# An eight-core transformer block: the first fetches in another order, bias rows as full-height products, and new instruction orders

## The diff under test

1. The first fetches go c, `mod_first`, x of batch 0, q and k weights, gate and up piece 0; before, they went c, gate and up piece 0, `mod_first`, q and k weights, x. What follows is as before.
2. Every product of a bias row takes all 128 partitions of `sel` and `rows` (low parts now at partition 64). `bias_qk` is gone, and each tile of `project_qk` ends with its own full product in all batches; `project_o` has one 256-column bias product a tile, four a batch, where it had two of 512 columns. `side_rows` and its semaphore are gone.
3. All lists but SyncE's are laid out anew. In the first part of TensorE's, `set_v` and `set_bv` come after the four tiles of `project_qk` of batch 0 instead of between them; in VectorE's, batch 0's `stats` come ahead of the first weight piece. The number of `idle` steps stays 12.

The diff, the lists cut to their beginnings:

```diff
-        w_fit:0:0 stats:0:0 w_fit:0:1 w_fill:0:0 set_rows project_qk:0:0 project_qk:0:1 w_fit:0:2 project_qk:0:2
-        shift:0:0 project_qk:0:3 shift:0:1 shift:0:2 shift:0:3 w_fill:0:1 w_fit:0:3 stats:1:0 w_fill:0:2 y_stats:0:0
...
+        stats:0:0 w_fit:0:0 w_fill:0:0 set_rows project_qk:0:0 w_fit:0:1 project_qk:0:1 w_fit:0:2 project_qk:0:2
+        project_qk:0:3 shift:0:0 shift:0:1 shift:0:2 shift:0:3 w_fit:0:3 w_fill:0:1 stats:1:0 y_stats:0:0 w_fill:0:2
...
-        set_c w_size:0:0 stats_join:0:0 norm:0:0 norm:0:1 norm:0:2 set_qk norm:0:3 turn_h:0:0 w_size:0:1 set_rows
-        project_qk:0:0 project_qk:0:1 split_rows project_qk:0:2 set_v project_qk:0:3 spread_g:0:0 w_turn:0:0
-        w_size:0:2 spread_r:0:0 fold_v:0:0 turn_r:0:0 side_rows stats_join:1:0 w_size:0:3 norm:1:0 norm:1:1
...
+        set_c stats_join:0:0 norm:0:0 norm:0:1 norm:0:2 norm:0:3 set_qk w_size:0:0 turn_h:0:0 set_rows project_qk:0:0
+        project_qk:0:1 split_rows project_qk:0:2 project_qk:0:3 w_size:0:1 w_size:0:2 set_v spread_g:0:0 fold_v:0:0
+        spread_r:0:0 turn_r:0:0 w_turn:0:0 w_size:0:3 spread_ln:0:0 stats_join:1:0 y_join:0:0 norm:1:0 norm:1:1
...
-        w_max:0:0 set_c w_scale:0:0 w_invert:0:0 w_step:0:0 stats:0:0 stats_means:0:0 w_max:0:1 w_scale:0:1 set_sa
-        w_invert:0:1 w_grid:0:0 set_qk turn_h:0:0 w_max:0:2 set_qk_row split_qk_row split_qk_row_low w_step:0:1
-        set_gates w_scale:0:2 set_rows project_qk:0:0 w_invert:0:2 project_qk:0:1 set_v split_rows project_qk:0:2
-        sum_heads:0:1 set_bv project_qk:0:3 w_max:0:3 states:0:0 sum_heads:0:3 guard_qk:0:0 invert_qk:0:0 w_scale:0:3
...
+        set_c stats:0:0 stats_means:0:0 w_max:0:0 w_scale:0:0 w_invert:0:0 set_sa w_max:0:1 set_qk w_scale:0:1
+        w_step:0:0 w_grid:0:0 turn_h:0:0 set_qk_row split_qk_row split_qk_row_low set_gates set_rows project_qk:0:0
+        w_max:0:2 w_invert:0:1 w_scale:0:2 project_qk:0:1 w_max:0:3 w_invert:0:2 split_rows sum_heads:0:1
+        project_qk:0:2 set_v project_qk:0:3 w_step:0:1 set_bv states:0:0 w_scale:0:3 sum_heads:0:3 guard_qk:0:0
+        fold_v:0:0 invert_qk:0:0 w_step:0:2 fold_v_low:0:0 w_grid:0:1 w_invert:0:3 w_grid:0:2 w_turn:0:0 attend:0:0
...
-        set_c set_qk turn_h:0:0 set_qk_row set_rows project_qk:0:0 project_qk:0:1 set_v project_qk:0:2 project_qk:0:3
-        set_bv spread_g:0:0 w_turn:0:0 states:0:0 idle:0:0 idle:0:1 idle:0:2 idle:0:3 fold_v:0:0 idle:0:4 turn_r:0:0
-        idle:0:5 attend:0:0 attend:0:1 idle:0:6 idle:0:7 idle:0:8 project_o:0:0 project_o:0:1 spread_ln:0:0
-        project_o:0:2 project_o:0:3 idle:0:9 idle:0:10 turn_h:1:0 idle:0:11 w_turn:0:1 w_turn:0:2 bias_qk:1:0
-        project_qk:1:0 bias_qk:1:1 project_qk:1:1 project_qk:1:2 project_qk:1:3 w_turn:0:3 states:1:0 spread_g:1:0
-        w_turn:0:4 fold_v:1:0 turn_tail:-:0.0 w_turn:0:5 turn_r:1:0 gate_up:0:0.0 attend:1:0 attend:1:1 gate_up:0:0.1
-        project_o:1:0 project_o:1:1 turn_tail:-:0.1 spread_ln:1:0 project_o:1:2 project_o:1:3 turn_h:2:0 gate_up:0:1.0
...
+        set_c set_qk turn_h:0:0 set_qk_row set_rows project_qk:0:0 project_qk:0:1 idle:0:0 project_qk:0:2
+        project_qk:0:3 idle:0:1 idle:0:2 set_v idle:0:3 set_bv states:0:0 spread_g:0:0 idle:0:4 fold_v:0:0 w_turn:0:0
+        idle:0:5 idle:0:6 turn_r:0:0 idle:0:7 attend:0:0 attend:0:1 idle:0:8 idle:0:9 project_o:0:0 project_o:0:1
+        spread_ln:0:0 project_o:0:2 project_o:0:3 turn_h:1:0 idle:0:10 idle:0:11 w_turn:0:1 w_turn:0:2 project_qk:1:0
+        project_qk:1:1 project_qk:1:2 project_qk:1:3 w_turn:0:3 spread_g:1:0 states:1:0 w_turn:0:4 fold_v:1:0
+        turn_r:1:0 attend:1:0 turn_tail:-:0.0 attend:1:1 gate_up:0:0.0 project_o:1:0 project_o:1:1 turn_tail:-:0.1
+        gate_up:0:0.1 spread_ln:1:0 project_o:1:2 project_o:1:3 turn_h:2:0 gate_up:0:1.0 w_turn:0:5 gate_up:0:1.1
...
@@ -175,8 +174,7 @@
 
 
     R_QK, R_YB, R_G, R_LN, R_END = 0, 2 * D, 3 * D, 5 * D, 8 * D
-    LO_ROW = 32
-    SIDE = 64
+    LO_ROW = 64
 
     x_v = x.rearrange("b (p t) d -> b p t d", t=T)
@@ -463,10 +461,10 @@
 
 
             fetch("c", c_in[:], c_cols)
+            fetch("mod_first", m_first[:], mod_first)
+            sp.dma_start(x_in[:], x_v[0]).then_inc(S["x_loaded"], 16)
+            fetch("qk", qk_w[:], qk_pack)
             fetch_gate_up(0)
-            fetch("mod_first", m_first[:], mod_first)
-            fetch("qk", qk_w[:], qk_pack)
-            sp.dma_start(x_in[:], x_v[0]).then_inc(S["x_loaded"], 16)
             fetch("vec_cols", v_cols[:], vec_cols)
             fetch("vec_rows", v_rows[:], vec_rows)
             fetch_gate_up(1)
@@ -771,13 +769,6 @@
                     reached(act, "rT_mm", b, KC, n)
                     act.activation(rT[:, n], tr_bank[n][:], ACT.Copy).then_inc(S["rT_ready"], 1)
@@ -771,13 +769,6 @@
                     reached(act, "rT_mm", b, KC, n)
                     act.activation(rT[:, n], tr_bank[n][:], ACT.Copy).then_inc(S["rT_ready"], 1)
 
-            def side_rows(*_):
-
-                act.wait_ge(U["qk_row_lo_ready"], 1)
-                act.wait_ge(U["rows_lo_ready"], 1)
-                act.activation(sel[SIDE:P], sel[0:SIDE], ACT.Copy).then_inc(U["rows_side_ready"], 1)
-                act.activation(rows[SIDE:P, 0:R_G], rows[0:SIDE, 0:R_G], ACT.Copy).then_inc(U["rows_side_ready"], 1)
-
             def fold_v(b, _):
 
                 reached(act, "wvs_mm", b, 1, 0)
@@ -866,7 +857,7 @@
                                ACT.Copy).then_inc(S["hqT_ready"], 1)
@@ -1392,7 +1379,7 @@
                 reached(pe, "f_ready", b, T, 2)
                 if b == 0:
                     pe.wait_ge(U["rows_lo_ready"], 1)
-                pe.matmul(tr_bank[0][:], sel[half(0), b], rows[half(0), R_G:R_G + 2 * D], start=True, stop=True).then_inc(S["g_mm"], 1)
+                pe.matmul(tr_bank[0][:], sel[:, b], rows[:, R_G:R_G + 2 * D], start=True, stop=True).then_inc(S["g_mm"], 1)
 
             def turn_h(b, _):
 
@@ -1406,33 +1393,25 @@
                         last = pe.transpose(tr_bank[k][:, t * P:(t + 1) * P], xn[:, t, k * P:(k + 1) * P], ident[:])
                 last.then_inc(S["hT_mm"], 1)
 
-            def bias_qk(b, first):
-
-                reached(pe, "x1_ready", b, T, 2 * first + 1, T)
-                reached(pe, "hT_hi_ready", b, KC, KC - 1)
-                reached(pe, "hT_lo_ready", b, KC, KC - 1)
-                for n in range(2):
-                    pe.matmul(qk_banks[first + 2 * n][:], sel[half(n), b], rows[half(n), R_QK:R_QK + 2 * D],
-                              start=True, stop=False)
-
             def project_qk(b, t):
 
                 reached(pe, "hT_hi_ready", b, KC, KC - 1)
                 reached(pe, "hT_lo_ready", b, KC, KC - 1)
                 if b == 0 and t == 0:
                     pe.wait_ge(U["wqk_lo_ready"], KC)
+                if t < 2:
+
+                    reached(pe, "x1_ready", b, T, 2 * t + 1, T)
                 tile = slice(t * P, (t + 1) * P)
                 pairs = []
                 for k in range(KC):
                     pairs += three(hT, wqk, (slice(None), k, tile), (slice(None), k))
                 for n, (a, w) in enumerate(pairs):
-                    last = pe.matmul(qk_banks[t][:], a, w, start=b == 0 and n == 0, stop=b > 0 and n == len(pairs) - 1)
-                if b == 0:
-                    if t == 0:
-                        pe.wait_ge(U["qk_row_lo_ready"], 1)
-                    last = pe.matmul(qk_banks[t][:], sel[half(0), b], rows[half(0), R_QK:R_QK + 2 * D], start=False,
-                                     stop=True)
-                last.then_inc(S["qk_mm"], 1)
+                    pe.matmul(qk_banks[t][:], a, w, start=n == 0, stop=False)
+                if b == 0 and t == 0:
+                    pe.wait_ge(U["qk_row_lo_ready"], 1)
+                pe.matmul(qk_banks[t][:], sel[:, b], rows[:, R_QK:R_QK + 2 * D], start=False,
+                          stop=True).then_inc(S["qk_mm"], 1)
 
             def states(b, _):
 
@@ -1489,27 +1468,22 @@
                     reached(pe, "bvs_ready", b, 1, 0)
                     reached(pe, "wvs_lo_ready", b, 1, 0)
                     reached(pe, "o_ready", b, KC, KC - 1)
-                    pe.wait_ge(U["rows_side_ready"], 2)
-                    for n in range(2):
-                        pe.matmul(qk_bank[n][:], sel[half(n), b],
-                                  rows[half(n), R_YB:R_YB + D].unsqueeze(1).broadcast_to([SIDE, 2, D]),
-                                  start=True, stop=True)
                 y = qk_bank[t // 2][:, t % 2 * D:(t % 2 + 1) * D]
                 tile = slice(t * P, (t + 1) * P)
+                pe.matmul(y, sel[:, b], rows[:, R_YB:R_YB + D], start=True, stop=False)
                 for k in range(KC):
                     for part in hT:
                         pe.matmul(y[:, k * P:(k + 1) * P], part[:, k, tile], identr[:], start=False, stop=False,
                                   skip_group_check=True)
                 for n in range(KC):
```

(112 more changed lines are left out.)

78 lines of the change are left out of this document (2 added, 76 removed).

## What the kernel has to compute

```python
mod = (silu(c) @ wmod).reshape(B, 6, 1, 256)          # sa, ca, ga, sb, cb, gb
h = layernorm(x) * (1 + ca) + sa
q = elu((h @ Wq + bq) @ Wq2 + bq2) + 1                # 16 heads of 16; k and v likewise, v without elu
out = (v @ (k.T @ q)) / ((q * k).sum() + 1e-6)        # per head
y = h + (out @ Wo + bo)
x = x + ga * (gamma * layernorm(y) + beta)
h = layernorm(x) * (1 + cb) + sb
gate, up = fp4(h) @ fp4(w_gate).T, fp4(h) @ fp4(w_up).T
x = x + gb * (fp4(silu(gate) * up) @ fp4(w_down).T)
```

## Baseline

| | before |
|---|---|
| time, median of 3 runs | 252.9 us (251.94 to 254.03) |
| the profiled execution's own time | 252.15 us |
| span of the slowest core | 250.4 us (cores: 247.8 to 250.4) |
| busy PE / DVE / POOL / ACT | 236.2 / 202.0 / 156.5 / 136.0 us |
| DVE busy of 10 us, at 0, 10, 20, 30, 40, 50 us | 2.15 / 6.14 / 7.45 / 8.83 / 9.50 / 9.68 |
| granted TensorE clock in the same stretches | 0.91 / 0.75 / 0.83 / 1.00 / 1.00 / 1.00 |
| VectorE's wait for gate and up piece 0, from the start | 6.99 us |
| PE busy of 20 us, at 60, 80, 100, 120, 140, 160, 180, 200 us | 18.41 / 19.91 / 19.43 / 20.00 / 20.00 / 20.00 / 18.34 / 19.80 |
| PE busy, 235 to 251 us | 11.53 |

### One profiled run, no edit

How to read it: one execution, slowest core, us unless ns; L and a number is a source line. 1 busy time by engine, 2 the same in 40 slices (tenths; PEclk the granted TensorE clock), 3 DMA queues, 4 the chain that set the end, 5 groups by cost and what they waited for, 6 DMA issues and landing times. The chain is left out here.

```text
span 250.4 us, 5070 instructions; the slowest of 8 cores (247.8 to 250.4 us)
## 1 busy us (share of the span) xinstructions
PE 236.2 (94%) x1686; PEld 201.5 (80%) x1686; DVE 202.0 (81%) x453; ACT 136.0 (54%) x267; POOL 156.5 (62%) x181
## 2 busy tenths in 40 slices
PE   7697999999989999999999999999998899999984
PEld 7683468878678887889889888899897799889973
DVE  0377889999957999789998989788898888885871
ACT  2126356665686777966467683564437365425331
POOL 7417156858885848975962775474848866562360
PEclk9687999999999999999999999999999999999999
DMA  5998000200002000002000002000000010002002
GB/s 113 305 307 297 1 0 4 84 5 0 3 0 84 4 0 0 3 3 86 0 3 0 1 0 88 3 0 1 3 0 1 31 55 0 0 0 86 3 1 86
DMA packets 3491, 10.40 MB, mean 42 GB/s; under 512 B 644, under 2 KB 900, under 8 KB 3208
## 3 DMA queue, kind: packets, MB, share of 16 engines
q1 hardware_dynamic: 3464, 10.06, 12.7%
HBM read 7.96 MB, written 2.10 MB: 40 GB/s over the span
## 5 line engine op out<-in xcount | busy, mean ns | idle before, releaser
L1253 PE MATMUL bank<-wgu_hi,tailT_hi 128*128 128x352 f32 x128 | 43.9, 343 | 0.8 <-ACT tailT_hi L844 0.7
L645 POOL TENSOR_TENSOR hq<-hq_t,hq_ds 128x704 f32<-128x704 f32 (+1 forms) x17 | 23.3, 1375 | 30.1 <-DVE hq_t L1223 30.1
L1253 PE MATMUL bank<-wgu_lo,tailT_hi 128*128 128x352 f32 x128 | 41.2, 322 | 0.0
L1253 PE MATMUL bank<-wgu_hi,tailT_lo 128*128 128x352 f32 x128 | 41.2, 322 | 0.0
L1582 PE MATMUL bank<-wdn,hqT 128*128 128x256 f32 x128 | 30.2, 379 | 0.0
L852 ACT ACTIVATE sg<-bank 128x352 f32<-128x352 f32 x32 | 14.8, 464 | 24.9 <-PE bank L1253 24.7
L636 POOL TENSOR_TENSOR hq_v<-hh,hq_r 128x704 f32<-128x704 f32 (+1 forms) x17 | 22.3, 1317 | 7.0 <-DVE hq_r L1209 6.9
L1582 PEld LDWEIGHTS bank<-wdn,hqT 128*128 128x128 f32 x128 | 23.7, 190 | 2.8
L1253 PEld LDWEIGHTS bank<-wgu_hi,tailT_hi 128*128 128x128 f32 x128 | 24.0, 188 | 2.1 <-ACT tailT_hi L844 1.0
L1253 PEld LDWEIGHTS bank<-wgu_lo,tailT_hi 128*128 128x128 f32 x128 | 24.0, 188 | 0.4
L1253 PEld LDWEIGHTS bank<-wgu_hi,tailT_lo 128*128 128x128 f32 x128 | 24.0, 188 | 0.0
(11 more groups left out here) (194 smaller groups left out, 648.3 us busy)
## 6 DMA issues: line engine op xcount, KB each, us to landing
x_in<-in_x SPq DMA_DIRECT2D x4, 512.0 KB, 3.5
out<-y_out SPq DMA_DIRECT2D x7, 256.0 KB, 2.3
gu_x<-in_gate_up_raw SPq DMA_DIRECT2D x2, 512.0 KB, 8.9
qk_w<-in_qk_pack SPq DMA_DIRECT2D x1, 1024.0 KB, 10.1
...
```

What stands on the lines that cost most here:

```text
L645: pool.tensor_tensor(blocks(hq[:, t % 2, c]), blocks(hq_g[:, c]), spread(hq_ds[:, t % 2, g]), ALU.mult).then_inc(S["hq_ready"], 1)
L1253: last = pe.matmul(out_, a, w, start=n == 0, stop=n == len(pairs) - 1)
```

## Timing with the edit

Change in run time: -1.4%.

| | before | after |
|---|---|---|
| time, median | 252.62 us (251.94 to 254.03, 4 runs) | 248.71 us (248.11 to 249.20, 4 runs) |
| ratio after / before | | 0.9859, 95% interval 0.9827 to 0.9891 |
| profiled execution's own time | 252.15 us | 249.20 us |
| span of the slowest core | 250.4 us | 247.5 us (cores: 244.8 to 247.5) |
| busy PE / DVE / POOL / ACT | 236.2 / 202.0 / 156.5 / 136.0 us | 231.6 / 200.2 / 156.6 / 134.9 us |

The kernel became 1.4% faster, 3.9 us; 249.9 us had been forecast.

What follows compares the result with a forecast made beforehand. TensorE was taken to bound the kernel from about 60 us on. From 252.9 us, 2 us over the three later batches and 1 us net from the start came off, giving 249.9 us, range 246.0 to 254.5.

Steps and rivals of the forecast that it cites:

- That TensorE bounds the kernel: Whole kernel: TensorE bounds it from about 60 us on, busy 18.3 to 20 of every 20 us until 220.
- That a 64-partition bias product costs more than its columns: Inside tiles: a half-height bias product takes 0.42 us to the next start, a 512-column product 0.23; neighbours start 0.1 late.
- The first batch's tiles: Batch 0: a full product ending each of 4 tiles saves about 0.35 us, 1.4 us in all.
- The three later batches: Later batches: full bias products save about 0.6 us a batch, 2 us over three, nearly all on the path.
- 0.15 us for each of two q/k pairs a batch: Later batches: a pair costs 0.43 us plus 0.2 at its sides, two full products 0.46; 0.15 saved, twice a batch.
- The gate and layer-norm rows: Bias rows of gate and layer norm in the later batches: full products save perhaps 0.1 us each.
- The start's net gain of 1 us: Start, batch 0: chain runs 2 us earlier, less some loss to later weight work; 1 us net.
- the wait on x: Start: x lands late and TensorE waits 1.0 us for the normalised x; that wait goes.
- the value weights moved behind the tiles: Batch 0: value weights come behind the tiles; counted within the chain running 2 us earlier, without its own size.
- late weight work: Start: first weight piece arrives microseconds later; its 3 us fall in VectorE gaps, some gain lost up to 60 us.
- The strongest way to a slower time: Weight work past 40 us delays first gate and up products, net 4 us: 256 us; slower by over 1%: 0.13.

## Looking back

### Why the prediction came out right in sum, and which terms were wrong

The main cause of the measured gain of 3.9 us (252.62 to 248.71) is the height of the bias products on TensorE. With full-height bias products as the only change, the kernel took 248.9 us against 251.71 on the same chip, 0.9875 times, and the whole change 0.9859 times. With the new fetch order and lists but the old half-height products it was 1.0107 times the kernel before; about 1.2 us of that kernel's time is a copy on ScalarE that its list put in the way.

- **That TensorE bounds the kernel** held. It is busy 94% of the span before and after, and 4.6 us less in all (236.2 to 231.6), with 8 matmuls more.
- **That a 64-partition bias product costs more than its columns** held, and was shown by itself: with full products everywhere but the 16 of q/k at 64 partitions, in the lists of before, the time went from 0.9875 to 1.0096 times the kernel before. A change of height takes 0.39 us there and back: the weight load that otherwise runs under the product ahead of it (27.51 us, its product at 27.74) starts only together with its own product (both at 28.24), and so does the one behind. The Trainium skill, page "TensorEngine Tiling (Array Packing)", section "Key Properties", says that changing the tiling mode, and not just the tile, drains TensorE. By that rule a product of another height between full ones costs a gap on either side; the trace agrees, with steps of 0.32, 0.43 and 0.33 us where products of one height are 0.23 us apart.
- **The first batch's tiles, forecast at 1.4 us saved**, gave it: with full-height products as the only change the stretch of the four tiles went from 10.33 to 8.94 us, and up to the states product 1.3 us were gained.
- **The three later batches, forecast at 2 us**, was the term of the wrong size: with full-height products as the only change they gave about 1 us. The step that failed was 0.15 us for each of two q/k pairs a batch, 0.9 us in all. The q/k tiles of the three batches together took 0.04 us less (6.66, 8.04 and 6.71 us before; 6.54, 7.86 and 6.97 after), or 0.3 us with the gap ahead of their first product. Only a pair between full products costs the 0.15 us (1.08 us from the product ahead to the second behind, where two full ones make it 0.92). The first pair of a batch follows transposes: there the pair and the first product behind it took 0.44 and 0.34 us, and without the pair that product takes 0.31 and two full bias products 0.46, as much. In batch 3 both pairs stood in a row and were cheaper than full products: 0.67 us and 0.33 for the product behind, against 0.31 and 0.92. The gate and layer-norm rows, forecast at 0.9 us for the three batches, came out near that: 0.09 us for each gate row, and the output stage, with its bias products and the layer-norm rows, went from 6.90, 7.50 and 11.95 us to 6.53, 7.12 and 11.98.
- **The start's net gain of 1 us** was summed from a chain 2 us earlier (the tiles, the wait on x, the value weights moved behind the tiles) less a loss for late weight work. Beyond the tiles, fetches and lists together gave nothing that can be measured: 0.9872 and 0.9859 times for the whole change in two comparisons, 0.9875 for the bias products alone. The first q/k tile did start 2.0 us earlier than with the bias products alone (23.3 against 25.3 us). What failed was the step by which the late weight work falls into gaps of VectorE and costs only some of the gain: VectorE made the last q and k features of batch 0 at the same moment in both kernels (35.98 and 36.01 us on the slowest core of each), though their tile was 3.2 us earlier in the change. The states product of batch 0 was then 0.6 us earlier, and the attention of batch 0 was 0.7 us later, with TensorE waiting 0.69 us for its masked state, 0.67 us for a row scaling behind it, and weight transposes of 0.9 us moved in between.
- **The strongest way to a slower time**, weight work pushed past 40 us, was real and small: at the states product of batch 1 the change was 1.1 us behind the bias products alone, and no more. In the old lists the new fetch order alone cost 6.0 us (257.72 against 251.71), since VectorE's first step waited 14.29 us for the gate weights and held the first modulation product for 9.39 us.

That the sum was near is in part luck. At the states product of batch 1 the change was 1.6 us ahead of the kernel before (66.8 against 68.4 us), and behind it gained 1.8 us more, near the 2 us forecast; but the bias products alone gained only 0.9 us there, and the other 0.9 us came with the new lists, to which the prediction gave nothing in that stretch. What stays open is 1.0 us by which the profile of the kernel with full bias products is ahead before its first bias product. Four of the eight cores of the kernel before show a granted clock of 0.50 to 0.70 somewhere from 20 to 26 us, and none with full products does; whether that is chance, no run separates.
